# Scores behind the latent unit moved to the end of their step, and the latent keys and values made inside the first steps

**Profiler page.** One profiled execution on the slowest core, in us unless ns is written; L12 is line 12 of the kernel. 1 busy time (PEld: TensorE's weight loads), 2 busy tenths in 40 slices (PEclk: granted clock), 3 DMA queues, 4 the chain that ended last, 5 costly groups with the idle time before them and its releaser, 6 DMA issues. The chain is left out here.

```text
span 1121.2 us, 27795 instructions
## 1 busy us (share of the span) xinstructions
PE 1031.6 (92%) x9640; PEld 856.2 (76%) x9641; DVE 594.5 (53%) x2167; ACT 538.3 (48%) x1735; POOL 458.8 (41%) x409
## 2 busy tenths in 40 slices
PE   5977898988989888689999999999998999999998
PEld 5855666666666665478888888888887888888887
DVE  7667767667676768623333333333332444544444
ACT  2245988989888888622222222222222223332332
POOL 8532987455444547743427071643601111001110
PEclk9988999999999999989999999999998999999999
DMA  8291433101010012143031313404001110111110
GB/s 282 75 329 48 129 120 97 24 9 31 9 24 17 16 23 96 37 150 141 28 140 44 125 41 127 140 28 140 28 15 43 57 58 26 40 47 56 56 38 19
DMA packets 53613, 82.77 MB, mean 74 GB/s; under 512 B 6032, under 2 KB 43024, under 8 KB 53264
## 3 DMA queue, kind: packets, MB, share of 16 engines
q1 hardware_dynamic: 39696, 43.80, 12.5%
q0 software_dynamic: 9600, 33.56, 8.5%
q10 hardware_dynamic: 4224, 4.19, 1.1%
HBM read 48.51 MB, written 26.74 MB: 67 GB/s over the span
## 5 line engine op out<-in xcount | busy, mean ns | idle before, releaser
L1207 PE MATMUL bank<-weights,fxh 128*128 x608 | 168.2, 399 | 1.3 <-DVE fxl L1259 1.2
L1363 PE MATMUL bank<-exh,weights 128*128 128x512 f32 x512 | 160.2, 394 | 2.8 <-PEq L1095 2.8
L1345 POOL DMA_INDIRECT gat<-yg_rows,slot x32 | 30.3, 948 | 245.6 <-DVE acc L1425 204.3
L1207 PEld LDWEIGHTS bank<-weights,fxh 128*128 128x128 f32 x608 | 112.5, 190 | 23.3 <-issue 1.8
L933 DVE CUSTOM_DVE_ANT_0 wraw<-bank,mask 128x128 f32<-128x128 f32 x512 | 117.6, 286 | 21.1 <-PE bank L630 20.5
L1264 DVE TENSOR_TENSOR hs<-sl,bank 128x512 f32<-128x512 f32 x76 | 52.3, 688 | 137.1 <-ACT sl L1131 137.0
L432 POOL TENSOR_TENSOR wraw<-wraw,fs 128x512 f32<-128x512 f32 (+1 forms) x80 | 80.0, 1000 | 92.7 <-DVE fs L955 74.8
L1131 ACT ACTIVATE sl<-bank 128x512 f32<-128x512 f32 x76 | 45.5, 599 | 146.9 <-PE bank L1207 146.9
L1226 PE MATMUL bank<-weights,hth 128*128 x608 | 113.6, 288 | 2.2 <-DVE htl L1271 2.2
L1363 PEld LDWEIGHTS bank<-exh,weights 128*128 128x128 f32 x512 | 97.0, 191 | 23.1 <-issue 3.0
L432 POOL TENSOR_TENSOR prob<-prob,fs 128x512 f32<-128x512 f32 (+1 forms) x80 | 80.0, 1001 | 75.7 <-DVE fs L955 61.5
(11 more groups left out here) (235 smaller groups left out, 2335.7 us busy)
## 6 DMA issues: line engine op xcount, KB each, us to landing
st<-in_w_t POOLq DMA_DIRECT2D x21, 1024.0 KB, 7.7
vs<-v SPq DMA_DIRECT2D x64, 96.0 KB, 2.2
xg_rows<-zrow SPq DMA_DIRECT2D x1, 4864.0 KB, 17.2
xin<-xg_rows SPq DMA_DIRECT2D x38, 128.0 KB, 2.0
yg_rows<-ysb SPq DMA_DIRECT2D x38, 128.0 KB, 1.7
acc<-in_x SPq DMA_DIRECT2D x8, 512.0 KB, 5.2
xn_rows<-xn_t ACTq DMA_DIRECT2D x8, 512.0 KB, 3.3
xn_cols<-xnt SPq DMA_DIRECT2D x1, 4096.0 KB, 11.9
```

The source lines that it names most:

```text
L1207: last_ = T.matmul(bank[2 * q + ab][:], st_[:, k, :], wt[:, bass.ds(par, 1), k, ab, 512 * q:512 * q + 512].rearrange("p o f -> p (o f)"), ...
L1363: last_ = T.matmul(bank[2 * (c % 2) + ab][:], wt[:, B0, k, ab, P * c:P * c + P], xs[:, k, :], start=(n == 0), stop=(n == 3 * KD - 1))
```

**Old kernel.**

| what | before |
|---|---|
| median of 3 runs (lowest to highest) | 1120.43 us (1120.16 to 1120.48) |
| profiled execution | 1122.89 us, span 1121.2 us |
| granted TensorE clock, mean | 0.982 |
| TensorE busy (PE) | 1031.6 us, 92% |
| VectorE (DVE) / ScalarE (ACT) / GpSimd (POOL) busy | 594.5 / 538.3 / 458.8 us |
| attention: first and last score product (L630) | 67.9 and 463.5 us |
| 306.1 to 353.0 us: PE, DVE, ACT, POOL busy, of 46.9 us | 41.37, 32.22, 40.79, 21.38 us |

**Task.**

```python
local = _local_window_attn(Q, K, V)          # 16 heads, window 64, softmax
GQ = (x @ wgq)                               # 8 latent heads of 16
GK = _pool_to_latents(x @ wgk)               # 64 latent keys
GV = _pool_to_latents(x @ wgv)               # 64 latent values
lsc = einsum('bhsd,bhnd->bhsn', GQ, GK) / sqrt(16)
lp = softmax(where(latent n <= s // 64, lsc, -inf))
rem = einsum('bhsn,bhnd->bhsd', lp, GV) @ r_out_w
out = (sigmoid(Q . gate_local) * local + sigmoid(Q . gate_remote) * rem) @ w_out
x = x + out + moe(xn)                        # 8 experts: expert 0 and the best of the other 7
```

**Patch.** On TensorE the score products of a step behind a latent unit (step 3 of each five) are issued after that step's transposes, tail product and projection piece, and ahead of its value products; all other scores stay first. The products that pool the latent keys and values, before step 0 until now, go into step 1, from a copy of their weights that ScalarE makes earlier (the score buffers lie over the weights). VectorE pools the rows in step 0 and prepares the latent keys and values in step 1, each behind its reading of scores. VectorE takes a projection piece (keys and one of the query halves) a step later, behind the reading of scores.

```diff
@@ -585,28 +585,36 @@
                     logits(NS - 1)
                     first_piece(7)
                     first_piece(8)
-                    pe.wait_ge(m["pooled"], 1)
-                    for k in range(KD):
-                        T.matmul(bank[5][:, 0:NL], wraw[:, k, 3 * D + P:3 * D + 2 * P], pool_t[:, k, 0, :], start=(k == 0), stop=(k == KD - 1))
-                    for k in range(KD):
-                        T.matmul(bank[5][:, 256:256 + P], pool_t[:, k, :, :].rearrange("p a n -> p (a n)"),
-                                 wraw[:, k, 3 * D + 2 * P:3 * D + 3 * P], start=(k == 0), stop=(k == KD - 1))
-                    for k in range(KD):
-                        last_ = T.matmul(bank[5][:, 384:384 + P], pool4[:, k, :, :].rearrange("p a n -> p (a n)"),
-                                         wraw[:, k, 3 * D + 2 * P:3 * D + 3 * P], start=(k == 0), stop=(k == KD - 1))
-                    last_.then_inc(m["gk_ps"], 1)
                     pe.wait_ge(m["lg_sb"], NS)
-                    pe.wait_ge(m["gk_done"], 1)
-
-                    def step(it, k):
+
+                    def latent_weights():
+
+                        w_ = wqt0[:].rearrange("p (k n) -> p k n", k=KD)
+                        pe.wait_ge(m["pooled"], 1)
+                        pe.wait_ge(m["wgkv"], 1)
+                        for k in range(KD):
+                            T.matmul(bank[5][:, 0:NL], w_[:, k, 0:P], pool_t[:, k, 0, :], start=(k == 0), stop=(k == KD - 1))
+                        for k in range(KD):
+                            T.matmul(bank[5][:, 256:256 + P], pool_t[:, k, :, :].rearrange("p a n -> p (a n)"), w_[:, k, P:2 * P],
+                                     start=(k == 0), stop=(k == KD - 1))
+                        for k in range(KD):
+                            last_ = T.matmul(bank[5][:, 384:384 + P], pool4[:, k, :, :].rearrange("p a n -> p (a n)"), w_[:, k, P:2 * P],
+                                             start=(k == 0), stop=(k == KD - 1))
+                        last_.then_inc(m["gk_ps"], 1)
+
+                    def scores(k):
                         s_ = k // NU
-
+                        if k == 1:
+                            latent_weights()
+                        if k == 2:
+                            pe.wait_ge(m["gk_done"], 1)
+                            pe.wait_ge(m["proj_a"], pa_before(FV))
                         if k < NT * UN:
                             t, u = unit(k)
                             i, b = t % SUP, s_ % 2
                             if k % NU == 0:
-                                pe.wait_ge(m["proj_a"], at(it, 2 * len(PA), len(PA) * s_ + (pa_before(FV) if k else len(PA))))
-                                pe.wait_ge(m["proj_d"], at(it, 2 * (NPC - len(PA)), (NPC - len(PA)) * (s_ + 1)))
+                                pe.wait_ge(m["proj_a"], len(PA) * s_ + (pa_before(FV) if k else 1))
+                                pe.wait_ge(m["proj_d"], (NPC - len(PA)) * (s_ + 1))
                                 if s_:
                                     pe.wait_ge(m["prev_k"], s_)
                                 else:
@@ -631,6 +639,13 @@
                                                              kt[32 * j:32 * j + 32, b, g2, c0:c0 + P], start=True, stop=True)
                                 last_.then_inc(m["s_ps"], 2)
 
+
+                    def step(it, k):
+                        s_ = k // NU
+
+                        if k % UN != FIRST[1]:
+                            scores(k)
+
                         n = k - LT
                         if 0 <= n < NT * UN:
                             pe.wait_ge(m["p_sc"], n + 1)
@@ -677,6 +692,9 @@
                                 if part == 0 and p == NPC - 1:
                                     last_.then_inc(m["half"], 1)
                             last_.then_inc(m["proj_ps"], 1)
+
+                        if k % UN == FIRST[1]:
+                            scores(k)
 
                         n = k - LP
                         if 0 <= n < NT * UN and n % UN not in FIRST:
...
+                    def latents(k):
+
+                        if k == 0:
+                            v.wait_ge(m["xt_pool"], NS)
+                            ch.link(V.tensor_reduce(pool_t[:, :, 0, :], eighth[:], AX.X, ALU.add))
+                            for a_ in range(4):
+                                ins = V.tensor_scalar(pool4[:, :, a_, :], pool_t[:, :, 0, 0:NH], NL / S, None, ALU.mult)
+                            ch.link(ins)
+                            for a_ in (1, 0):
+                                ins = V.tensor_scalar(pool_t[:, :, a_, :], pool_t[:, :, 0, :], NL / S, None, ALU.mult)
+                            ins.then_inc(m["pooled"], 1)
+                            gates(None, 0)
+                        if k == 1:
+                            v.wait_ge(m["gk_ps"], 1)
+                            V.tensor_tensor(gkbd[:], bank[5][:, 0:NL].rearrange("p (o n) -> p o n", o=1).broadcast_to([P, GH, NL]),
+                                            hmask[:].rearrange("p (h o) -> p h o", o=1).broadcast_to([P, GH, NL]), ALU.mult)
+                            for b in range(2):
+                                ins = V.tensor_scalar(gvp[:, :, HD * b:HD * b + HD], bank[5][:, 256:256 + P].rearrange("p (a b d) -> p a b d", b=2, d=HD)[:, :, b, :],
+                                                      pmask[:, b:b + 1], None, ALU.mult)
+                            for a_ in range(4):
+                                ins = V.tensor_scalar(gvh[:, :, HD * a_:HD * a_ + HD], bank[5][:, 384:384 + P].rearrange("p (c a d) -> p c a d", a=4, d=HD)[:, :, a_, :],
+                                                      qrow[:, a_:a_ + 1], None, ALU.mult)
+                            ins.then_inc(m["gk_done"], 1)
+
+                    v.wait_ge(m["wgkv"], 1)
+                    v.wait_ge(m["wprep"], 1)
 
                     def step(it, k):
                         s_ = k // NU
...
@@ -934,6 +960,12 @@
                                                                  -HD ** -0.5, 3.0e38, ALU.add, ALU.min, mx[k % 2][:, c:c + 1])
                                     if c % 2:
                                         ins.then_inc(m["s_rd"], 1)
+
+                        latents(k)
+
+                        ps, p, part = piece(k - 1)
+                        if p is not None and p not in PA and part == KD - 1:
+                            take_piece(it, ps, p, bank[5])
 
                         if k % NU == 0 and 0 < s_ < NS:
                             gates(None, s_)
@@ -956,9 +988,6 @@
                         if k != 5:
                             routing(k)
 
-                        ps, p, part = piece(k)
-                        if p is not None and p not in PA and part == KD - 1:
-                            take_piece(it, ps, p, bank[5])
 
                     steps(v, step)
 
@@ -1006,6 +1035,9 @@
                         if s == 4:
                             a.wait_ge(m["wqt_ps"], 1)
                             A.copy(wqt0[:], bank[6][:]).then_inc(m["wqt_sb"], 1)
+                        if s == 6:
+                            a.wait_ge(m["wg_ps"], 1)
+                            A.copy(wqt0[:].rearrange("p (k n) -> p k n", k=KD), wraw[:, :, 3 * D + P:3 * D + 3 * P]).then_inc(m["wgkv"], 1)
```

More of the change, by code:

```diff
@@ L103, in moe_block @@
         names = """consts early w_in bn rcp_d x_norm_t xt_ps xt_pool xt_act lg_ps lg_sb rstd_a rstd_d wprep pool_zero
-            pooled zero_out rt_exp rt_oh rt_pre rt_done gk_ps gk_done gmats wqt_ps wqt_sb wg_ps wg_sb x_hi x_lo half
+            pooled zero_out rt_exp rt_oh rt_pre rt_done gk_ps gk_done gmats wqt_ps wqt_sb wgkv wg_ps wg_sb x_hi x_lo half
             proj_ps proj_a proj_d prev_k gate_e s_ps s_rd p_exp f_mul f_rdy p_sc rt_rd pt_ps pt_a pv
@@ L804, in _ @@
                         logits(None, s)
[L805 to L812, removed]
                     def gates(it, s_):
@@ L820, in gates @@
                         V.reciprocal(gr_, gr_).then_inc(m["gate_e"], 1)
[L822 to L832, removed]
                     bc = lambda a, n: a.rearrange("p (t o) -> p t o", o=1).broadcast_to([P, NT, n])
```

**Forecast.** In attention, TensorE, VectorE and ScalarE hand each tile round, with VectorE's 3.86 us chain from the moved scores passing any delay on. 1120.4 + 30 for later scores - 7 for later-taken pieces = 1143 us, range 1116 to 1157.

**Outcome.** New time over old: 1.0355, so slower.

| what | before | after |
|---|---|---|
| median (lowest to highest) | 1120.30 us (1116.03 to 1120.48, 4 runs) | 1158.74 us (1157.99 to 1160.67, 4 runs) |
| ratio to before, 95% interval | 1 | 1.0355 (1.0327 to 1.0383) |
| profiled execution, span | 1122.89 us, 1121.2 us | 1159.34 us, 1157.6 us |
| first latent scores to last pair scores | 71.33 to 463.10, 391.8 us | 70.18 to 501.00, 430.8 us |
| last pair scores to the end of the span | 658.1 us | 656.6 us |

The change makes the kernel 3.55% slower, 38.4 us by the medians. All of it lies in the attention stage: that is 39.0 us longer in the trace, while its start and everything behind it are within 1.5 us of before.

What follows compares the result with a forecast made beforehand.

Steps and rivals of the forecast that it cites:

- a delay of the late scores is not absorbed: Attention tiles: VectorE's 3.86 us chain starts from the scores behind the latent unit, so whatever delays them delays the next tile.
- The later taking of projection pieces by VectorE: Attention tiles: returns most of TensorE's 6.6 us wait for mixed rows and spares VectorE a wait; about 7 us in all.
- At the start: First attention steps: first scores come sooner, but pooling and gates then stand before the latent scores; no gain expected.
- The price of the delay: Scores behind the latent unit: half of 32 tiles 1.4 us later, half 0.6 us; about 30 us lost.
- The term without a piece: Tiles with no projection piece ahead of the moved scores: estimated 0.6 us later, for half of 32 tiles.
- The other side: Chain from the moved scores to the next has hidden slack; TensorE regains half of 16.9 us and the 6.6 us: 1105 us; faster 0.20.

**Why the prediction had the side right and the size too small.**

The forecast was slower, 1143 us with a range of 1116 to 1157; 1158.74 us was measured. The side and the mechanism held; the sum fell short by 16 us, just outside the range.

**The main cause.** The pair scores behind the latent unit (the late scores) moved behind other work of TensorE leave VectorE with nothing to read, and the next scores can't start until VectorE has read these. With the late scores put first in their step again, and the rest of the change kept, the kernel took 1110.8 us instead of 1158.7: the move costs 47.9 us. The move alone, made on the kernel before, cost 46.9 us.

**That a delay of the late scores is not absorbed, as VectorE's work behind them sets when the next scores start: right in the main.** In the third tile of the fifth super-tile the late scores came 1.66 us later behind the latent scores than before, and the next scores followed after 3.86 us in both kernels. When VectorE made the latent sums while it stood still, ahead of the late scores, the time fell by 19.0 us to 1139.7: the chain on VectorE set the pace. Part of the 19.0 us is the clock, which fell less often; but in tiles 16 to 27, where it was 1.00, the mean gap from the late scores to the next was 3.39 us with the sums ahead, against 4.20 us with the sums where the change leaves them and the clock held at 1.00 by products of no use. ScalarE stood still too: its waits for what VectorE reads from the scores grew from 17.3 to 61.5 us, and how much of the loss passes through it isn't separated. The sums did not slip in by themselves: VectorE stood still for 2.35 us ahead of the late scores, while the latent sums, whose inputs ScalarE had ended 1.97 us before VectorE went on (328.58 against 330.55 us), stood behind them in its list. The Trainium skill, "TensorE: Matmul & The Clock Gate", section "Architectural detail: the array is 16× 32×32, not 1× 128×128", says that ScalarE and VectorE are strict first-in, first-out; for VectorE this trace agrees, with that wait of 2.35 us.

**The later taking of projection pieces by VectorE: right in its size.** About 7 us were expected back. With only these parts of the change the kernel was 8.0 us faster than before, 1110.8 against 1118.8 us. In the traces, tiles 4 to 27, which the first steps don't touch, account for it: 285.8 against 294.3 us. TensorE's wait for the mixed rows at the output product, of which most was expected back, fell from 6.6 to 2.5 us. At the start nothing was expected; whether it gained or lost isn't resolved.

**The price of the delay: the step that failed.** The prediction took 1.4 us for a tile with a projection piece ahead of the late scores, read from one tile, and 0.6 us for a tile without, an estimate that it read from no row; 30 us in all. Two things made it 47.9 us:

- *The clock*, which the sum left out. In tiles 16 to 27 before the change TensorE's longest wait was 1.21 us, in every second tile, and the clock stayed at 1.00; after it every second tile has two waits of 0.8 to 1.2 us within 6 us, and in some tiles the granted clock then falls to half for more than 3 us. With products of no use ahead of the transposes where TensorE waited, the clock of tiles 4 to 27 stayed at 1.00 and the kernel took 1144.9 us, 13.8 us less. That is the smaller part of the loss. The Trainium skill, "TensorE: Matmul & The Clock Gate", section "A second HAM failure mode: psum-queue depth-cycling" (HAM is the page's name for what sets this clock), tells of a kernel whose clock swings between its two levels because TensorE idles briefly and often between groups of products. This trace agrees: waits of 1.19 and 1.16 us, then a granted clock of 0.50.
- *Tiles that differ from the one shown.* In tiles 4 to 15 the latent unit is half as wide, so before the change the late scores came 2.0 us behind the latent ones, not 2.9 us as in tiles 16 to 27. After it they come 4.1 to 4.4 us behind in both kinds: the transposes that now stand ahead of them wait for ScalarE's copies (17.9 us in all) and, in the first tiles of the second and third super-tile, 2.2 us each for GpSimd. Between the kernel with the late scores put first again and the one with products of no use, both at full clock in these tiles, a late tile (16 to 27) lost 0.97 us (12.28 to 13.24), but an early one (4 to 15) 1.50 us (11.54 to 13.04). The term without a piece was the worse sized: 0.56 us in the late tiles, but 1.35 us in the early ones, against 0.6; with a piece it was 1.37 and 1.65 us, against 1.4. The tile shown was a late one. Over the whole kernel the loss at full clock is 34 us (1144.9 against 1110.8), 4 us over the forecast, as far as the products of no use cost nothing themselves.

That the late tiles came so close is in part luck. The prediction let the whole delay pass on to the next tile, 1.0 us in the mean; at full clock the late scores of these tiles came 1.32 us later behind the latent ones (2.93 to 4.25), and 0.97 us of it was lost.

**The other side**, that slack behind the late scores absorbs the delay, for 1105 us, was wrong: TensorE's wait at the late scores fell from 19.5 to 0.9 us, but its wait at the transposes of the mixed rows, which come behind VectorE's reading of the late scores, rose from 5.0 to 34.5 us.

**What to carry to other kernels.**

When two engines hand the same banks to and fro, a wait at the hand-over is part of a loop: filling it with other work is free only if the other engine isn't held up by it. Measure the loop from hand-over to hand-over, in each kind of tile, before moving what starts it, and rather fill the standing time of the engine that reads. And count new short waits of TensorE twice: as time, and for the clock, which cost 13.8 of the 47.9 us here.

**What the runs showed of the hardware that was not expected.**

- Work that does nothing made the kernel faster: with products of no use ahead of transposes that TensorE waited for, ten in about half of the tiles and six in the rest, its granted clock from 200 to 440 us was 1.00 instead of 0.93 to 1.00, and the kernel took 13.8 us less.
- Single waits of 1.21 us, in every second of tiles 16 to 27, left the clock at 1.00 before the change. After it two waits of 1.19 and 1.16 us, 5.4 us apart from start to start of what came behind them, were followed by a clock of 0.50 for more than 3 us; two of 1.10 and 1.16 us, 4.8 us apart, were not. What tells the two cases apart stays open.
